# Graph attention on one core: the next batch's row of sums goes through device memory instead of TensorE

**Profiler page.** The page is one execution under the profiler, slowest core; times in us unless marked ns, Lnnn a source line. Parts: engine busy times, 40 slices in busy tenths (PEclk is TensorE's granted clock), DMA queues, the critical chain, the costliest instruction groups (busy, mean ns, idle before and its releaser), DMA issues.

```text
span 1746.0 us, 24314 instructions
## 1 busy us (share of the span) xinstructions
PE 1702.8 (98%) x7866; PEld 770.5 (44%) x7866; DVE 1508.3 (86%) x2345; ACT 1261.1 (72%) x1580; POOL 510.1 (29%) x465
## 2 busy tenths in 40 slices
PE   5999999999999999999999999999999999999998
PEld 3444444444444444444444444444444444444443
DVE  8989889798897989889897997979989699896748
ACT  7877579766797757976578766886669776697535
POOL 0003137120471305603065120741127310271002
PEclk9999999999999999999999999999999999999999
DMA  8998779977799777988779877897778987698415
GB/s 278 212 248 214 167 185 261 250 201 197 201 261 237 206 184 209 266 234 204 189 215 269 220 192 206 218 265 213 197 187 246 241 220 175 193 261 228 94 36 169
DMA packets 604654, 368.90 MB, mean 211 GB/s; under 512 B 407920, under 2 KB 538992, under 8 KB 604528
## 3 DMA queue, kind: packets, MB, share of 16 engines
q1 hardware_dynamic: 604528, 367.36, 80.0%
HBM read 235.14 MB, written 33.55 MB: 154 GB/s over the span
## 4 chain that ended last, share of the span: by engine, by line
PE 80%; DVE 7%; DMA 5%; issue 4%; ACT 3%; SPq 0%; DVEq 0%; ACTq 0%; POOLq 0%; POOL 0%
PE main L790 21%; PE main L792 21%; PE main L791 21%; PE proj L759 17%; DMA xt<-x_parts 2%; DVE prob_lo L987 1%; ACT acc L606 1%; DMA adj_sb<-in_adj 1%; DVE acc L1044 1%; DVE score L977 1%; DVE junk_d L899 1%; ACT acc L599 1%; DVE mask L1016 1%; DMA out_y<-acc 0%; DVE val_lo L999 0%
## 5 line engine op out<-in xcount | busy, mean ns | idle before, releaser
L790 PE MATMUL main<-val_hi,prob_hi 128*128 128x512 f16 x2032 | 770.5, 379 | 0.0
L792 PE MATMUL main<-val_hi,prob_lo 128*128 128x512 f16 x2032 | 770.1, 379 | 0.0
L791 PE MATMUL main<-val_lo,prob_hi 128*128 128x512 f16 x2032 | 770.1, 379 | 0.0
L759 PE MATMUL proj<-w_hi,xt 128*128 128x512 f16 x1024 | 328.2, 382 | 11.4 <-DVE val_lo L999 6.0
L987 DVE TENSOR_TENSOR prob_lo<-score,prob_hi 128x2048 f16<-128x2048 f32 x124 | 283.2, 2284 | 55.5 <-ACT prob_hi L561 55.5
L792 PEld LDWEIGHTS main<-val_hi,prob_lo 128*128 128x128 f16 x2032 | 198.8, 98 | 239.8
L790 PEld LDWEIGHTS main<-val_hi,prob_hi 128*128 128x128 f16 x2032 | 198.8, 98 | 237.6 <-issue 0.3
L791 PEld LDWEIGHTS main<-val_lo,prob_hi 128*128 128x128 f16 x2032 | 198.9, 98 | 235.9 <-issue 0.3
L1044 DVE TENSOR_TENSOR acc<-main,acc 128x512 f32<-128x512 f32 x384 | 260.6, 679 | 44.8 <-PE main L792 42.6
L977 DVE CUSTOM_DVE_ANT_0 score<-mask_t,score 128x2048 f32<-128x2048 bf16 x124 | 286.1, 2308 | 0.0
L561 ACT ACTIVATE prob_hi<-score 128x2048 f16<-128x2048 f32 x124 | 235.9, 1902 | 58.8 <-PE main L792 58.7
(11 more groups left out here) (101 smaller groups left out, 1384.5 us busy)
## 6 DMA issues: line engine op xcount, KB each, us to landing
adj_sb<-in_adj SPq DMA_DIRECT2D x256, 512.0 KB, 4.8
x_ring<-in_x SPq DMA_DIRECT2D x240, 256.0 KB, 5.2
x_sb<-in_x SPq DMA_DIRECT2D x123, 256.0 KB, 5.3
out_y<-acc SPq DMA_DIRECT2D x28, 768.0 KB, 3.9
out_y<-acc SPq DMA_DIRECT2D x21, 512.0 KB, 3.1
mask_t<-mask SPq DMA_TRANSPOSE x248, 3.3
prob_hi<-in_x SPq DMA_DIRECT2D x3, 1024.0 KB, 9.8
xt<-x_parts SPq DMA_TRANSPOSE x128, 3.8
```

The lines of the kernel that those rows point to most:

```text
L759: last = nc.tensor.matmul(proj[:, :], xt[:, pt % 2, side, k * P:(k + 1) * P], r_[:, k, :], start=(k == 0 and n == 0), stop=(k == KT - 1 an ...
L790: nc.tensor.matmul(main[k][:, :], ph, val_hi[:, first + j, :], start=(j == 0), stop=False)
L791: nc.tensor.matmul(main[k][:, :], ph, val_lo[:, first + j, :], start=False, stop=False)
L792: last = nc.tensor.matmul(main[k][:, :], pl, val_hi[:, first + j, :], start=False, stop=(j == GT - 1))
```

**Old kernel.**

- time, median of 3: 1743.67 us (1743.15 to 1747.61)
- profiled execution: time, span: 1747.83 us, 1746.0 us
- TensorE (PE) busy: 1702.8 us, 98%
- VectorE (DVE) busy: 1508.3 us, 86%
- ScalarE (ACT) busy: 1261.1 us, 72%
- GpSimd (POOL) busy: 510.1 us, 29%
- TensorE clock granted, mean: 0.997 of full
- hardware DMA queue: 367.36 MB, 80.0% of 16 engines' span

**Reference program.**

```python
# x: (8, 2048, 512) f32; adj: (8, 2048, 2048) int32; W: (512, 512); a: (1024, 1)
Wh = x @ W
s_i, s_j = Wh @ a[:512, 0], Wh @ a[512:, 0]
e = leaky(s_i[:, :, None] + s_j[:, None, :])         # leaky slope 0.2
e = where(adj > 0, e, -9e15)
attention = softmax(e, axis=1)
h = einsum('bij,bjf->bif', attention, Wh)
out = layernorm(x + leaky(h))
```

**Modification.** The row no longer passes through GpSimd, TensorE and ScalarE. The 16 columns of s1, the largest sum of |x| as a 17th, and 15 columns of zeros form `columns` (128 by 32). VectorE transposes it in blocks of 32 by 32 once per batch; four writes of 17 by 32 numbers put the blocks in order in device memory as a row of 17 x 128 numbers; one transfer reads that row into all 128 partitions. `si`, `s2`, the scale and the factor that undoes it now each have two halves, used by turns from batch to batch, so that the copies at the switch are gone. In SyncE's queue the four writes stand at step 9 ahead of the load of adj, and the read behind it, ahead of the load of x. `scales` moves from step 11 to step 10. For the first batch the row is still spread by TensorE.

```diff
-    SPREADS = {6: 0, 7: 1, 8: 2, 9: 3, 10: 4}
+    ROW_OUT, SCALE = max(SUMS) + 1, max(SUMS) + 2
+    COLS = STEPS + 1
+    SQ = 32
...
+    row = nc.dram_tensor("row", (SQ * P,), f32, kind="Internal").ap()
...
-        si = sb("si", [P, N])
-        si_next = sb("si_next", [P, N])
...
+        spread_row = sb("spread_row", [P, 2, COLS * P])
+        si, row_max = spread_row[:, :, 0:N], spread_row[:, :, N:COLS * P]
...
+        columns = sb("columns", [P, SQ])
+        turned_columns = sb("turned_columns", [P, SQ])
+        s1, l1max = columns[:, 0:STEPS], columns[:, STEPS:COLS]
+        s2 = sb("s2", [P, 2, STEPS])
...
+            def write_row(b):
+                wait(sp, row_turned, b - 1, 1, 1)
+                wait(sp, row_in, b - 1, 16, 0)
+                for q in range(P // SQ):
+                    sp.dma_start(row.rearrange("(t q p) -> q t p", q=P // SQ, p=SQ)[q, 0:COLS, :],
+                                 turned_columns[SQ * q:SQ * q + COLS, :]).then_inc(row_out, 16)
+
+            def read_row(b):
+                wait(sp, row_out, b - 1, 16 * (P // SQ), 16 * (P // SQ))
+                wait(sp, rect_done, b - 1, STEPS, 0)
+                wait(sp, max_read, b - 1, 1, 0)
+                sp.dma_start(spread_row[:, b % 2, :],
+                             row[0:COLS * P].rearrange("(o n) -> o n", o=1).to_broadcast([P, COLS * P])).then_inc(row_in, 16)
...
                 if real(b, l, CAST - 1):
                     turn_mask(*place(b, l + CAST - 1))
+                if l == ROW_OUT and follows(b):
+                    write_row(b + 1)
                 if real(b, l, CAST + 1):
                     load_adj(*place(b, l + CAST + 1))
+                if l == ROW_OUT and follows(b):
+                    read_row(b + 1)
                 if real(b, l, TURN):
                     load_x(*place(b, l + TURN))
...
-                else:
-                    wait(act, switched, b - 1, 1, 1)
-                nc.scalar.activation(score_of(b, t), si[:, :], ACT.Prelu, bias=s2[:, t:t + 1],
+                elif t == 0:
+                    wait(act, row_in, b - 1, 16, 16)
+                    wait(act, sums_vec, b, 2 * STEPS, 2 * STEPS)
+                nc.scalar.activation(score_of(b, t), si[:, b % 2, :], ACT.Prelu, bias=s2[:, b % 2, t:t + 1],
...
-                    if k == 1 and spreads(b, l - 1) in range(GROUPS):
-                        spread_sums(b + 1, SPREADS[l - 1])
                     if k == 1 and real(b, l, SPLIT):
                         project(*place(b, l + SPLIT))
-                    if k == IT - 1 and spreads(b, l) in range(GROUPS):
-                        turn_parts(b + 1, SPREADS[l])
-                if spreads(b, l) == GROUPS:
-
-                    wait(pe, spread_read, b + 1, GROUPS, GROUPS)
-                    spread_max(b + 1)
...
+            def turn_columns(b):
+                if b == 1:
+                    dve.wait_ge(pad_made, 1)
+                wait(dve, sums_vec, b, 2 * STEPS, 2 * STEPS)
+                wait(dve, scale_part, b, 3, 1)
+                wait(dve, row_out, b - 1, 16 * (P // SQ), 0)
+                nc.vector.transpose(turned_columns[:, :], columns[:, :]).then_inc(row_turned, 1)
...
-                if l == STEPS - RECT and follows(b):
-                    switch(b + 1)
+                if l == SCALE and follows(b):
+                    scales(b + 1)
                 if follows(b):
                     for t in SUMS.get(l, ()):
                         sum_tile(b + 1, t)
                 if l == max(SUMS) and follows(b):
                     largest_sum(b + 1)
+                    turn_columns(b + 1)
```

More of the change, by code:

```diff
@@ L87, in graph_attention_resnorm @@
         junk_d = sb("junk_d", [P, 2, D], bf16)
-        s1 = sb("s1", [P, STEPS])
-        s2_next = sb("s2_next", [P, STEPS])
-        s2 = sb("s2", [P, STEPS])
+        columns = sb("columns", [P, SQ])
+        turned_columns = sb("turned_columns", [P, SQ])
+        s1, l1max = columns[:, 0:STEPS], columns[:, STEPS:COLS]
+        s2 = sb("s2", [P, 2, STEPS])
         l1 = sb("l1", [P, STEPS])
@@ L93, in graph_attention_resnorm @@
         small = sb("small", [P, 16])
-        l1max, xmax, xinv = (small[:, c:c + 1] for c in range(3))
-        xscale, unscale_cur, unscale = (small[:, c:c + 1] for c in range(5, 8))
+        xmax, xinv = (small[:, c:c + 1] for c in range(2))
+        xscale, unscale = [small[:, c:c + 1] for c in (4, 5)], [small[:, c:c + 1] for c in (6, 7)]
         wmax, wtop, winv, wscale, wunit = (small[:, c:c + 1] for c in range(9, 14))
@@ L132, in graph_attention_resnorm @@
         junk_a = pb("junk_a", [P, 2, D])
-        aux_b = aux[0:PR, 0:P // 2].bitcast(bf16)
         turned = junk_a[:, :, :].rearrange("p s d -> p (s d)").bitcast(bf16)
@@ L145, in graph_attention_resnorm @@
         const_made = sem("const_made")
+        pad_made = sem("pad_made")
         xfirst_in = [sem(f"xfirst_in{k}") for k in range(GROUPS)]
@@ L189, in graph_attention_resnorm @@
         sums_act = sem("sums_act")
[L190 to L193, removed]
+        row_turned = sem("row_turned")
+        row_out = sem("row_out")
+        row_in = sem("row_in")
         spread_done = sem("spread_done")
@@ L198, in graph_attention_resnorm @@
         scale_done = sem("scale_done")
-        switched = sem("switched")
-        unscale_done = sem("unscale_done")
         block = ctx.enter_context(nc.Block())
-        LEAD = {s.name: 1 for s in (hleaky_done, main_done, bn_done, rstd_part, norm_done, resid_done,
-                                    parts_turned)}
+        LEAD = {s.name: 1 for s in (hleaky_done, main_done, bn_done, rstd_part, norm_done, resid_done)}
         LEAD.update({s.name: 16 for s in stored})
@@ L246, in follows @@
             return 0 <= b < B - 1
-        def spreads(b, l):
-            return SPREADS.get(l) if follows(b) else None
         def ends(b, l, after):
@@ L424, in _ @@
             nc.gpsimd.memset(ident[:, :], 0.0).then_inc(const_made, 1)
-            nc.gpsimd.memset(ones_b[:, :], 1.0).then_inc(const_made, 1)
-            nc.gpsimd.memset(own[:, :, :], 0.0).then_inc(const_made, 1)
+            nc.gpsimd.memset(columns[:, COLS:SQ], 0.0).then_inc(pad_made, 1)
             nc.gpsimd.memset(half[:, :], -0.5).then_inc(const_made, 1)
-            pool.wait_ge(const_made, 4)
+            pool.wait_ge(const_made, 2)
             nc.gpsimd.affine_select(out=ident[:, :], in_=ident[:, :], compare_op=ALU.not_equal, fill=1.0,
                                     base=0, pattern=[[-1, P]], channel_multiplier=1).then_inc(const_made, 1)
[L431 to L435, removed]
-            nc.gpsimd.tensor_copy(ident_b[:, :], ident[:, :]).then_inc(const_made, 1)
[L438 to L452, removed]
+            pool.wait_ge(const_made, 3)
+            nc.gpsimd.tensor_copy(ident_b[:, :], ident[:, :]).then_inc(const_made, 1)
             def step(b, l):
-                if spreads(b, l) in range(GROUPS):
-                    parts(b + 1, SPREADS[l])
                 e = ends(b, l, 1)
@@ L518, in sum_first @@
                     nc.scalar.activation(junk_a[:, t % 2, :], x_first(t), ACT.Abs, accum_out=l1[:, t:t + 1]).then_inc(sums_act, 1)
-            def take_spread(b, k):
-                wait(act, spread_done, b, GROUPS + 1, k + 1)
-                nc.scalar.activation(si_next[:, GT * P * k:GT * P * (k + 1)], aux[:, :], ACT.Copy).then_inc(spread_read, 1)
             def take_spread_first(k):
                 act.wait_ge(spread_done, k + 1)
-                nc.scalar.activation(si[:, GT * P * k:GT * P * (k + 1)], main[k][:, :], ACT.Copy).then_inc(spread_read, 1)
+                nc.scalar.activation(si[:, 0, GT * P * k:GT * P * (k + 1)], main[k][:, :], ACT.Copy).then_inc(spread_read, 1)
             def rectify(b, t):
@@ L585, in split_x @@
                     wait(act, scale_done, pb_, 1, 1)
-                nc.scalar.activation(x_parts[:, pt % 2, 0, :], value, ACT.Copy, scale=xscale).then_inc(xhi_done, 1)
+                nc.scalar.activation(x_parts[:, pt % 2, 0, :], value, ACT.Copy, scale=xscale[pb_ % 2]).then_inc(xhi_done, 1)
             def keep_first(b, it):
@@ L597, in scale_rows @@
                 if it == 0:
-                    wait(act, unscale_done, b, 1, 1)
-                nc.scalar.activation(acc[:, it, :], acc[:, it, :], ACT.Prelu, scale=unscale,
+                    wait(act, scale_done, b, 1, 1)
+                nc.scalar.activation(acc[:, it, :], acc[:, it, :], ACT.Prelu, scale=unscale[b % 2],
                                      alpha=ALPHA).then_inc(hleaky_done, 1)
@@ L622, in step @@
                         split_x(*x_tile)
-                if spreads(b, l - 1) in range(GROUPS):
-                    take_spread(b + 1, SPREADS[l - 1])
                 if real(b, l, RECT):
@@ L731, in spread, with spread_max @@
                 return nc.tensor.matmul(bank[:, k * P:(k + 1) * P], column.to_broadcast([P, P]), ident[:, :], start=True, stop=True)
[L733 to L746, removed]
```

(55 more changed lines are left out.)

**Outcome.** Run time went down by 0.9%.

The kernel after the change took 1729.76 us (median of four runs, 1726.23 to 1730.69) against 1744.16 us before: a ratio of 0.991, with a 95% interval of 0.9895 to 0.9925. When it was measured again beside the experiments it took 1726.97 us against 1743.70, a ratio of 0.9903 (0.9885 to 0.992). So it is 14 to 17 us faster, 0.9 to 1.0%. The profiled execution took 1730.69 us with a span of 1728.9 us.

What follows compares the result with a forecast made beforehand. The prediction took TensorE to bound the kernel in its steady state: 25 us leave its queue, counted as 20 after the next waits, giving 1724 us, range 1715 to 1737; faster 0.86.

Steps and rivals of the forecast that it cites:

- ScalarE's copies and VectorE's copy at the switch: ScalarE's 28 copies (0.575 us each) and VectorE's copy at the switch go as well; claimed slack, not path.
- The sum of what leaves TensorE: Over seven crossings, turns, spreads, maxima and waits for part rows leave TensorE's queue: together 25 us, counted as 20.
- The four turns per crossing: Turns of the parts on TensorE: rows matmuls start 0.46 us apart around one, 0.24 over pace; 28 are 6.7 us.
- The 28 spreads: Four spreads per crossing on TensorE, each taking one place at the pace: 0.22 x 28 = 6.2 us.
- The maxima: Maxima of the seven crossings on TensorE: 14 matmuls of 0.275 us, 3.9 us leaving its queue.
- The wait for the part rows: TensorE stood 8.6 us for VectorE's part rows; claimed to leave the time.
- the next wait behind: TensorE's waits for the turned x and the values' low part take some of the 25 us back, leaving 20.
- the write and the read together would fit: Per crossing, small write and 1.1 MB read fit before the old row's completion, about 19 us after the stretch began.
- The read was forecast at 4 to 7 us: Read of about 1.1 MB per crossing, in the stretch just after the last sums: some 4 to 7 us.
- the busy share of the DMA engines: DMA busy 0.72 just after the last sums, below 0.8 over the span; basis for the read's 4 to 7 us.
- The way to slower: SyncE waits for the write; mask, x, turned x late: 4 us TensorE idle per crossing, about 1752 us; slower 0.06.
- the forecast of 20 us: Net gain on TensorE over seven crossings: 25 us leaving its queue, less what the next wait behind takes back.

**Why the prediction was right in its direction and range, and too large by a few microseconds.**

The main cause of the gain is TensorE's queue. The kernel runs at TensorE's pace, and the change takes ten small matmuls per batch crossing off it. With these put back alone, from constant data and with nothing waiting for them, the kernel took 1746.7 us, against 1743.9 us for the kernel before beside it and 1727.0 and 1729.8 us with the change in its two measurements: the gain was gone. That the rest of the change, its relief and its new read together, brings nothing is shown by the same run, which still had ScalarE's 28 copies, VectorE's part rows and GpSimd's splitting taken away and was yet 0.15% slower than before (0.05 to 0.24%).

- That ScalarE's copies and VectorE's copy at the switch were slack was right. The run with the ten matmuls put back shows it for all of them. With only the buffers in halves, so that the copies at the switch and the seven waits of 1.5 us for them were gone, the kernel took 1743.95 us against 1743.91.
- The sum of what leaves TensorE was forecast at 25 us and is about 22, and its terms were off in both directions, so that the total came out near by luck in part. The four turns per crossing were right (6.7 us). The 28 spreads were put down at the pace of a 512-column matmul, 6.2 us; the starts of their neighbours lie 0.63 us apart, so they cost 0.41 us each, 11.5 us. The maxima were priced by durations, 3.9 us; matmuls overlap, and by the starts they cost 0.22 us per crossing, 1.5 us.
- The wait for the part rows was the term that was taken too large by most: 8.6 us were counted. Of these, 6.1 us were idle time of the weight load, which runs beside the matmuls; the matmuls themselves waited 2.5 us. Only the latter can come off.
- That the next wait behind takes some of it back was right for the turned x and not for the low part of the values, whose waits stayed at 6.0 and 5.8 us. The prediction counted 5 us for both, and the waits of TensorE's matmuls for the turned x rose from 5.4 us to 11.1 in the first profile of the changed kernel and to 9.6 in its second. But it named no cause. For 3.8 and 2.8 us of them the cause is the new read: these stand 17 to 19 us behind the last sums and vanish when the read is made an eighth or moved; waits of 6.7 and 6.4 us then remain, near those of before.
- That the write and the read together would fit was right for the row and missed what stands behind it. The read was forecast at 4 to 7 us and took 9.2, and the row was still in time. That forecast did not follow from the busy share of the DMA engines: by the stretch it was read from, 181 GB/s at a share of 0.72, the 1.1 MB would take about 4.4 us with the engines to itself and about 16 in the share left free (estimates). But the turn of x issued 1.6 us behind the read in the last crossing took 8.8 us to land, and TensorE waited. With the read issued behind that turn, the turn landed in 3.4 us, the waits fell from 9.6 to 6.4 us and the kernel took 1723.6 us against 1727.0 beside it.
- The way to slower, SyncE held up until the write has landed, did not happen: the profile has one such wait of 0.2 us, as issuing four writes and two loads of adj took longer than the landing. What did come late behind the row's transfers was one turn of x, which stopped TensorE for up to 1.6 us per crossing instead of the 4 us that were counted for this case.

Together: 19.7 us of places and 2.5 us of waits go, 5.7 us of new waits for the turned x come (4.2 in the second profile), 16.5 us are left (18.0); 14.4 and 16.7 us were measured in the two comparisons, 17.1 us between the first profiled spans. Of the terms of the forecast of 20 us, the waits of the weight load (6.1 us) and the maxima (2.4 us) were too much, and the spreads were 5.3 us too little.

**What to carry to other kernels.**

Where one engine's queue is the clock, price what you take off it by the starts of its neighbours, not by durations and not by the idle time of its weight loads. A new transfer in an ordered queue was paid here by what was issued right behind it: try it behind the transfer that the bounding engine waits for next, even if it then lands at the last moment. And copies and waits on engines with slack could be removed here in tens of microseconds without the time moving.

**What the runs showed of the hardware that was not expected.**

A matmul with 12 rows of weights and 512 columns took about twice the place of a 128-row one in a stream of these: 0.31 us from the start before it and 0.32 us to the one after, where 0.22 is the pace; 0.63 less 0.22 is 0.41. So it is in all crossings wherever nothing was waited for, and with constant data too. What makes the gap was not tried.

In the profiled start of the kernel after the change TensorE's granted clock was at the lower of its two levels for a while (0.50 of full from 20 to 30 us, where it was busy for 6.95 of 10 us, after 6.56 of the 10 us ahead); before, and with the small matmuls put back, it was 1.00 there, with 6.94 of 10 us busy. The first crossing's sums were complete at 174.3 us, against 176.4 before and 173.3 with the small matmuls put back, so what the lower clock costs is not shown. It does not belong to the change alone: the mean granted clock was 0.992 in this execution, and from 0.991 to 0.999 in those of the kernel before. Why the clock differed stays open.
